# Row maxima and sums ahead of the masked rows' buffers: score rows and prologue 192 bytes further on in SBUF

## The chip, the cores and the metric

One core of a Trainium2 chip runs the kernel. The metric is the device time of one execution in microseconds; before the change it is 819.66 us, the median of three runs (818.82 to 819.75).

## The reference

A graph layer with a residual and a layer norm. There are N = 4096 nodes with D = 256 features, float32 throughout, and a boolean 4096 x 4096 adjacency matrix with about 1% ones.

```python
lQ, lK, lV = masked_x @ Wlq, x @ Wlk, x @ Wlv + blv
gQ, gK, gV = masked_x @ Wgq, x_bar @ Wgk, x_bar @ Wgv + bgv
es, eV = masked_x @ Wes, masked_x @ Wev + bev
local = where(adj, lQ @ lK.T * scale, -1e9)
m = max(local.max(axis=1), gQ @ gK.T * scale, es)
le, ge, ee = exp(local - m), exp(gQ @ gK.T * scale - m), exp(es - m)
den = le.sum(axis=-1) + ge + ee
res = le / den @ lV + ge / den * gV + ee / den * eV
out = layernorm(x + maximum(res, masked_x))
```

Here x_bar is the mean of x over the nodes, so the global and the "own" term are one number per row each.

## The kernel before

**Prologue (about 65 us).** Eight blocks of 512 rows of x are loaded, turned by TensorE, split into a high and a low part (`xs_hi`, `xs_lo`), and multiplied into keys (`kt_hi`, `kt_lo`) and values (`val`, high and low side by side). Each float32 product is made of three passes of TensorE (`three_passes`, L488 to L490): high by high, high by low, low by high.

**Main loop.** The 4096 rows of masked_x are 32 tiles of 128 rows. Two tiles are a pair: the even tile is `par` 0, the odd one `par` 1, with buffers `score0`/`score1`, `tops0`/`tops1`, `parts0`/`parts1`, `mt_hi0`/`mt_hi1`. Pairs 0, 1 and 15 are written out; pairs 2 to 14 are a loop on each engine. A tile is eight slots of 512 keys. In slot j TensorE makes the scores of the tile (six matmuls of 512 columns, weights `mt_hi`, `mt_lo`), then the weighted values of a block that lies `VALUE_LAG` = 6 slots back (twelve matmuls of 256 columns, weights `pt_hi`, `pt_lo`, L488 to L490 as well). So slots 0 to 5 work on the values of the tile two before, slots 6 and 7 on those of the tile before.

**What the other engines do in a slot.** VectorE adds the mask to the scores, writes them to `score` and puts the block's row maximum into a column of `tops` (L887). After slot 7 it reduces `tops` to the negated row maximum (L895). ScalarE then takes the exponentials of the two other terms from `tops` into `parts` (L708) and those of the row in four pieces of 1024 keys, in place in `score`, with each sum in a column of `parts` (L711). VectorE turns a piece in squares of 32 x 32 (L918, `score` to `turned`); SyncE stores it to DRAM (`spare`) and loads it back into `score` with the squares in their turned places (L337, L345), four DMAs of 128 KB for each piece. ScalarE copies a block of it, rounded, to `pt_hi` (L722); VectorE writes the rest, `score` minus `pt_hi`, to `pt_lo` (L925). TensorE needs both for the values of the next slot (`pe.wait_ge(pt_ready, u + 1)`, L609). GpSimd writes the next tile's mask bias into `score` (L428). Rows that are done get their residual and their norm on VectorE, through `own`, `acc`, `fin_in` and `y`.

**Order on VectorE in slot 0:** turn a piece of the previous tile (L918, waits for that piece's exponentials), mask the scores (L887), then the low part of the block that TensorE needs in slot 1 (L925).

**Addresses.** SBUF buffers lie one behind the other in the order in which they are declared, each rounded up to 32 bytes in a partition. `tops` has 10 floats (40 bytes, 64 rounded), `parts` 6 floats (24 bytes, 32 rounded); there are two of each, so 192 bytes. Prologue buffers (`x_in` to `xmean`) and the main loop's (`score` to `fin_in`) share one stretch.

Of the kernel before, what the change touches and what calls it, by code (L numbers as in the profile page):

```python
# [6 lines left out]
F32 = mybir.dt.float32  # L7
# [5 lines left out]
P = 128  # L13
# [6 lines left out]
BLOCKS = N // KEYS  # L20
SUB = KEYS // P
EDGES = (0, 2, 4, 6, 8)
PIECES = len(EDGES) - 1
# [87 lines left out]
def gnn_resnorm(nc, x, adj, masked_x, wlq, wlk, wlv, blv, wgq, wgk, wgv, bgv, wes, wev, bev, out):  # L111
# [15 lines left out]
    with ExitStack() as ctx:  # L127
        def sb(name, shape, dt, where=ctx):
            return where.enter_context(nc.sbuf_tensor(name, shape, dt))
# [19 lines left out]
        minus_half = small[:, 15:16]  # L149
        adj_in = sb("adj_in", [P, N], U8)  # L150
        m_in = sb("m_in", [P, C, 2, P], F32)
        mt_hi = [sb(f"mt_hi{k}", [P, C, P], F32R) for k in range(2)]
        mt_lo = [sb(f"mt_lo{k}", [P, C, P], F32R) for k in range(2)]

# [20 lines left out]
        xmean = sb("xmean", [P, C, P], F32, prep)  # L175
        prep.close()
        score = [sb(f"score{k}", [P, N], F32) for k in range(2)]
        tops = [sb(f"tops{k}", [P, 2 + BLOCKS], F32) for k in range(2)]
        parts = [sb(f"parts{k}", [P, PIECES + 2], F32) for k in range(2)]
        own = sb("own", [P, D], F32)  # L180
        by_gv = sb("by_gv", [P, D], F32)
        by_bev = sb("by_bev", [P, D], F32)
# [930 lines left out]
```

## Time and profile before

| what | value |
|---|---|
| median of 3 runs | 819.66 us (818.82 to 819.75) |
| the profiled execution | 821.08 us, its span 819.3 us |
| TensorE matmul busy | 803.5 us, 98% of the span |
| weight load busy | 727.1 us, 89% |
| VectorE busy | 658.8 us, 80% |
| ScalarE busy | 339.3 us, 41% |
| GpSimd busy | 254.5 us, 31% |
| DMA | 172.42 MB, mean 210 GB/s; the main queue's packets take 70.9% of 16 engines' span |
| granted TensorE clock, mean | 0.994 |

PE stands for TensorE's matmuls, PEld for its weight loads, DVE for VectorE, ACT for ScalarE, POOL for GpSimd, SP for SyncE. A row's time is from the start of the span. Ends of matmuls are modelled, so the pace of TensorE is read from one start to the next.

### The profile page before, as it was taken

The page shows a single profiled execution, that of the slowest core. Times are in us where ns is not written, and L with a number is a line of the kernel's source. Part 1 is how long each engine was busy: PE and PEld are TensorE (multiplying, and loading weights), DVE is VectorE, ACT ScalarE, POOL GpSimd, SP SyncE. Part 2 cuts the span into 40 slices and gives each one's busy share as a digit, 9 for nine tenths or more (in the row PEclk, how much of TensorE's full clock was granted, in tenths as well). Part 3 has the DMA queues.
Part 4 walks back from the last instruction along what each step waited for, and adds up shares of the span by engine and source line. Part 5 has one row for each costly group of instructions (what it writes and reads, how often), then busy time and mean ns, then how long its engine had stood idle before and what let it go on. Part 6 is the DMA issues. An engine that isn't in the chain of part 4 may idle for free.

```text
span 819.3 us, 16980 instructions
## 1 busy us (share of the span) xinstructions
PE 803.5 (98%) x5206; PEld 727.1 (89%) x5206; DVE 658.8 (80%) x1383; ACT 339.3 (41%) x594; POOL 254.5 (31%) x295
## 2 busy tenths in 40 slices
PE   7999999999999999999999999999999999999995
PEld 7897899999999999999999999998999999999985
DVE  3777878888888888888888888888888888888874
ACT  2441533344444443344444433344444433344451
POOL 0004233333332333333332333333332233333310
PEclk9999999999999999999999999999999999999998
DMA  7212587787878688786868788776877788787843
GB/s 225 77 51 52 180 252 233 224 245 218 228 205 245 198 254 247 225 236 214 230 206 243 200 248 250 224 240 215 228 211 233 212 236 250 231 239 223 253 121 115
DMA packets 154405, 172.42 MB, mean 210 GB/s; under 512 B 46992, under 2 KB 130064, under 8 KB 154384
## 3 DMA queue, kind: packets, MB, share of 16 engines
q1 hardware_dynamic: 154384, 172.15, 70.9%
q8 instruction: 11, 0.18, 0.1%
q14 instruction: 10, 0.08, 0.0%
HBM read 101.84 MB, written 70.25 MB: 210 GB/s over the span
## 4 chain that ended last, share of the span: by engine, by line
PE 93%; DVE 3%; DMA 2%; issue 1%; ACT 1%; SPq 1%; POOL 0%; POOLq 0%; DVEq 0%; ACTq 0%
PE ps L488 31%; PE ps L490 30%; PE ps L489 30%; DMA spare<-turned 1%; PE ps L510 1%; SPq L345 1%; DVE turned L918 0%; DVE v_sum L804 0%; PE ps L502 0%; DMA score<-spare 0%; DVE score L887 0%; ACT val L676 0%; ACT score L711 0%; PE ps L577 0%; ACT xs_hi L671 0%
## 5 line engine op out<-in xcount | busy, mean ns | idle before, releaser
L722 ACT ACTIVATE pt_hi<-score 128x512 fp32r<-128x512 f32 x252 | 158.7, 631 | 332.6 <-PE ps L490 290.3
L428 POOL TENSOR_SCALAR score<-adj_in 128x1024 f32<-128x1024 uint8 x128 | 135.8, 1061 | 513.3 <-DVE pt_lo L925 409.0
L488 PE MATMUL ps<-val,pt_hi 128*128 128x256 f32 x1024 | 287.2, 280 | 4.9 <-DVE pt_lo L925 4.7
L490 PE MATMUL ps<-val,pt_lo 128*128 128x256 f32 x1024 | 285.8, 279 | 0.0
L489 PE MATMUL ps<-val,pt_hi 128*128 128x256 f32 x1024 | 285.2, 278 | 0.0
L887 DVE CUSTOM_DVE_ANT_0 score<-ps,score 128x512 f32<-128x512 f32 x256 | 173.8, 680 | 89.7 <-PE ps L490 88.0
L488 PEld LDWEIGHTS ps<-val,pt_hi 128*128 128x128 f32 x1024 | 193.0, 188 | 18.0 <-DVE pt_lo L925 7.0
L489 PEld LDWEIGHTS ps<-val,pt_hi 128*128 128x128 f32 x1024 | 194.2, 190 | 10.3
L488 PE MATMUL ps<-kt_hi,mt_hi 128*128 128x512 f32 x512 | 202.9, 396 | 0.2 <-DVE mt_lo L768 0.2
L490 PE MATMUL ps<-kt_hi,mt_lo 128*128 128x512 f32 x512 | 202.3, 395 | 0.0
L489 PE MATMUL ps<-kt_lo,mt_hi 128*128 128x512 f32 x512 | 201.5, 394 | 0.0
L490 PEld LDWEIGHTS ps<-val,pt_lo 128*128 128x128 f32 x1024 | 193.0, 188 | 0.0
L925 DVE TENSOR_TENSOR pt_lo<-score,pt_hi 128x512 fp32r<-128x512 f32 x252 | 185.6, 737 | 8.1 <-ACT pt_hi L722 7.9
L918 DVE STREAM_TRANSPOSE turned<-score 128x1024 f32<-128x1024 f32 x126 | 156.2, 1239 | 21.1 <-ACT score L711 21.1
L711 ACT ACTIVATE score<-score,small 128x1024 f32<-128x1024 f32 x128 | 145.6, 1138 | 0.0
L490 PEld LDWEIGHTS ps<-kt_hi,mt_lo 128*128 128x128 f32 x512 | 96.2, 188 | 22.8
L488 PEld LDWEIGHTS ps<-kt_hi,mt_hi 128*128 128x128 f32 x512 | 96.2, 188 | 12.5 <-DVE mt_lo L768 0.7
L489 PEld LDWEIGHTS ps<-kt_lo,mt_hi 128*128 128x128 f32 x512 | 96.8, 189 | 11.7
L708 ACT ACTIVATE parts<-tops,small 128x2 f32<-128x2 f32 x32 | 9.4, 295 | 90.5 <-DVE small L895 90.5
L439 POOL TENSOR_SCALAR by_bev<-bev_all,parts 128x256 f32<-128x256 f32 x32 | 40.4, 1264 | 0.0
L437 POOL TENSOR_SCALAR by_gv<-gv,parts 128x256 f32<-128x256 f32 x32 | 30.0, 938 | 13.8 <-ACT parts L708 11.0
L444 POOL TENSOR_TENSOR by_gv<-by_gv,by_bev 128x256 f32<-128x256 f32 x32 | 23.6, 737 | 4.4
(98 smaller groups left out, 576.5 us busy)
## 6 DMA issues: line engine op xcount, KB each, us to landing
spare<-turned SPq DMA_DIRECT2D x126, 512.0 KB, 4.2
score<-spare SPq DMA_DIRECT2D x504, 128.0 KB, 3.6
adj_in<-in_adj_dram SPq DMA_DIRECT2D x64, 256.0 KB, 3.4
x_in<-in_x_dram SPq DMA_DIRECT2D x8, 512.0 KB, 3.5
m_in<-in_L_gnn_masked_x_dram SPq DMA_DIRECT2D x64, 64.0 KB, 2.8
fin_in<-in_L_gnn_masked_x_dram SPq DMA_DIRECT2D x32, 128.0 KB, 2.2
fin_in<-in_x_dram SPq DMA_DIRECT2D x32, 128.0 KB, 4.2
out_dram<-y SPq DMA_DIRECT2D x32, 128.0 KB, 2.9
```

The source lines that it names most:

```text
L428: gp.tensor_scalar(score[par][:, cols], adj_in[:, cols], -1.0, MASKED, ALU.add, ALU.mult).then_inc(bias_ready, 1)
L437: gp.tensor_scalar(by_gv[:], gv[:], parts[par][:, PIECES:PIECES + 1], None, ALU.mult).then_inc(gv_scaled, 1)
L439: gp.tensor_scalar(by_bev[:], bev_all[:], parts[par][:, PIECES + 1:PIECES + 2], None, ALU.mult).then_inc(bev_scaled, 1)
L444: gp.tensor_tensor(by_gv[:], by_gv[:], by_bev[:], ALU.add).then_inc(shared_ready, 1)
L488: pe.matmul(o, w_hi, m_hi, start=start, stop=False, skip_group_check=True)
L489: pe.matmul(o, w_hi, m_lo, start=False, stop=False, skip_group_check=True)
L490: return pe.matmul(o, w_lo, m_hi, start=False, stop=stop, skip_group_check=True)
L711: act.activation(score[par][:, cols], score[par][:, cols], ACT.Exp, bias=neg_max[par][:], accum_out=parts[par][:, piece:piece + 1]).then_i ...
L722: act.activation(by_squares(pt_hi[g % 2][:]), transposed(i, par, g, by_tensor_engine(i, par, g)), ACT.Copy).then_inc(pt_hi_ready, 1)
L887: dve.tensor_tensor_reduce(mine, ps[:, S_BANK + j % S_BANKS, :], mine, 1.0, LOWEST, ALU.add, ALU.max, tops[par][:, 2 + j:3 + j]).then_inc( ...
L918: dve.transpose(turned[:, piece].rearrange("p b (k q) -> p k b q", q=B), score[par][:, piece_keys(piece)].rearrange("p (k b q) -> p k b q" ...
L925: dve.tensor_tensor(by_squares(pt_lo[g % 2][:]), transposed(i, par, g, by_tensor_engine(i, par, g)), by_squares(pt_hi[g % 2][:].bitcast(F32)),
```

## The change

Two lines are moved up in the list of buffers; nothing else differs, and every engine's instructions are the same and stand in the same order.

```diff
@@ -149,6 +149,8 @@
         minus_half = small[:, 15:16]
         adj_in = sb("adj_in", [P, N], U8)
         m_in = sb("m_in", [P, C, 2, P], F32)
+        tops = [sb(f"tops{k}", [P, 2 + BLOCKS], F32) for k in range(2)]
+        parts = [sb(f"parts{k}", [P, PIECES + 2], F32) for k in range(2)]
         mt_hi = [sb(f"mt_hi{k}", [P, C, P], F32R) for k in range(2)]
         mt_lo = [sb(f"mt_lo{k}", [P, C, P], F32R) for k in range(2)]
 
@@ -175,8 +177,6 @@
         xmean = sb("xmean", [P, C, P], F32, prep)
         prep.close()
         score = [sb(f"score{k}", [P, N], F32) for k in range(2)]
-        tops = [sb(f"tops{k}", [P, 2 + BLOCKS], F32) for k in range(2)]
-        parts = [sb(f"parts{k}", [P, PIECES + 2], F32) for k in range(2)]
         own = sb("own", [P, D], F32)
         by_gv = sb("by_gv", [P, D], F32)
         by_bev = sb("by_bev", [P, D], F32)
```

Bytes in a partition at which the buffers start, in the two built programs:

| buffer | before | after | before, after: past a multiple of 256 |
|---|---|---|---|
| `tops0` | 197376 | 160512 | 0, 0 |
| `mt_hi0` (the other `mt` likewise) | 160512 | 160704 | 0, 192 |
| `x_in0`, `score0` | 164608 | 164800 | 0, 192 |
| `xs_hi0` | 172800 | 172992 | 0, 192 |
| `score1` | 180992 | 181184 | 0, 192 |
| `kt_hi`, `val` | 16512, 82048 | the same | 128, 128 |
| `m_in` | 158464 | the same | 0, 0 |
| `own`, `acc` | 197568, 200640 | the same | 192, 192 |
| `pt_hi0`, `turned`, `fin_in` | 202688, 210880, 227264 | the same | 192, 192 |

## Rows read from the trace of the kernel before

**Rows 1.** The page: span, TensorE's busy time, granted clock in 40 slices.
```profile
span 819.3 us, 16980 instructions
...
PE 803.5 (98%) x5206; PEld 727.1 (89%) x5206; DVE 658.8 (80%) x1383; ACT 339.3 (41%) x594; POOL 254.5 (31%) x295
...
PEclk9999999999999999999999999999999999999998
```

**Rows 2.** The page: the chain that ended last, share of the span.
```profile
PE 93%; DVE 3%; DMA 2%; issue 1%; ACT 1%; SPq 1%; POOL 0%; POOLq 0%; DVEq 0%; ACTq 0%
```

**Rows 3.** Stretches: length; PE, PEld, DVE busy on `pt_lo` alone; clock; DMA share, GB/s.
```profile
416.11:438.96 22.85, 8.85 (x32) 6.01 (x32) 5.93 (x8) 1.00 0.71 215
438.96:462.08 23.12, 8.98 (x32) 6.01 (x32) 5.94 (x8) 1.00 0.82 235
```

**Rows 4.** Timeline, an even tile's slots 0 and 1: start us, us, engine, what.
```profile
416.42 0.69 DVE L887 CUSTOM_DVE_ANT_0 score<-ps,score 128x512 f32<-128x512 f32 x1 [0.34 <-PE ps L490]
...
417.35 0.30 ACT L708 ACTIVATE parts<-tops,small 128x2 f32<-128x2 f32 x1 [2.54 <-DVE small L895]
417.56 1.14 ACT L711 ACTIVATE score<-score,small 128x1024 f32<-128x1024 f32 x1
...
418.91 1.25 DVE L918 STREAM_TRANSPOSE turned<-score 128x1024 f32<-128x1024 f32 x1 [0.61 <-ACT score L711]
...
420.67 0.69 DVE L925 TENSOR_TENSOR pt_lo<-score,pt_hi 128x512 fp32r<-128x512 f32 x1
...
421.41 0.40 PE L490 MATMUL ps<-kt_hi,mt_lo 128*128 128x512 f32 x1
421.42 0.19 PEld L488 LDWEIGHTS ps<-val,pt_hi 128*128 128x128 f32 x1
```

**Rows 5.** Timeline, the odd tile ahead of it, the same places.
```profile
393.30 0.69 DVE L887 CUSTOM_DVE_ANT_0 score<-ps,score 128x512 f32<-128x512 f32 x1 [0.27 <-PE ps L490]
...
397.62 0.69 DVE L925 TENSOR_TENSOR pt_lo<-score,pt_hi 128x512 fp32r<-128x512 f32 x1
...
398.30 0.40 PE L490 MATMUL ps<-kt_hi,mt_lo 128*128 128x512 f32 x1
398.36 0.19 PEld L488 LDWEIGHTS ps<-val,pt_hi 128*128 128x128 f32 x1
```

**Rows 6.** Groups by line and shape: busy us, mean ns; idle time before.
```profile
L488 PEld LDWEIGHTS ps<-val,pt_hi 128*128 128x128 f32 x1024 | 193.0, 188 | 18.0 <-DVE pt_lo L925 7.0
...
L488 PEld LDWEIGHTS ps<-kt_hi,mt_hi 128*128 128x128 f32 x512 | 96.2, 188 | 12.5 <-DVE mt_lo L768 0.7
...
L768 DVE TENSOR_TENSOR mt_lo<-m_in,mt_hi 128x256 fp32r<-128x256 f32 x32 | 13.6, 426 | 1.1
...
L955 DVE TENSOR_TENSOR acc<-acc,fin_in 128x256 f32<-128x256 f32 x31 | 13.0, 419 | 0.0
...
L671 ACT ACTIVATE xs_hi<-ps 128x512 fp32r<-128x512 f32 x16 | 9.4, 595 | 3.7 <-PE ps L510 3.7
...
L925 DVE TENSOR_TENSOR pt_lo<-ps,pt_hi 128x512 fp32r<-128x512 f32 x4 | 2.8, 688 | 2.2 <-ACT pt_hi L722 2.2
...
L722 ACT ACTIVATE pt_hi<-ps 128x512 fp32r<-128x512 f32 x4 | 2.4, 599 | 8.5 <-PE ps L602 8.5
```

**Rows 7.** Line L925, 390 to 400 us: ns, lowest, median, highest; first, last start.
```profile
L925 DVE TENSOR_TENSOR pt_lo<-score,pt_hi x4: 685/686/1125, 390.5 to 400.0; 128x512 fp32r<-128x512 f32 x4
```

**Rows 8.** DMA queue, packets, MB, share of 16 engines: 28.5 to 31.5 us (a load of `x_in`).
```profile
q1 hardware_dynamic: 528, 0.52, 56.8%
```

**Rows 9.** The same view, 418.5 to 420.0 us (a load of `fin_in`).
```profile
q1 hardware_dynamic: 144, 0.13, 25.8%
```

**Rows 10.** Timeline: a copy of ScalarE that waits for a landing, and its reader.
```profile
431.81 0.63 ACT L722 ACTIVATE pt_hi<-score 128x512 fp32r<-128x512 f32 x1 [2.43 <-DMA score<-spare]
...
433.64 0.69 DVE L925 TENSOR_TENSOR pt_lo<-score,pt_hi 128x512 fp32r<-128x512 f32 x1
```

**Rows 11.** The chain that ended last, in order of time, at the end of the program.
```profile
804.97 2.95 DMA score<-spare
```

## The prediction

> **What bounds the kernel now.** I read the page's busy times first: matmuls cover 803.5 of 819.3 us, at a clock granted at its upper level in nearly every slice [rows 1]. The chain that ended last says the same: 93% of it is TensorE [rows 2]. Busy matmuls can hide a slow pace, so I then looked at the two halves of one pass of the loop. They have the same work, yet the stretch from 416.11 takes 22.85 us and the next one 23.12 us [rows 3]; in the second one the 32 matmuls and 32 weight loads on `pt_lo` are the same in number, the loads are as long (6.01 us both), and the matmuls come out 0.13 us longer. The difference of 0.27 us recurs in all thirteen passes of the loop.
>
> The timeline tells where it starts. In slot 1 TensorE needs `pt_lo` of a block that VectorE makes at the end of slot 0. In the even tile VectorE's L925 ends at 420.67 + 0.69 = 421.36, the weight load starts at 421.42, which is 0.01 us after the matmul ahead of it started (421.41): that is how far apart they are all through the loop, so TensorE did not wait [rows 4]. In the odd tile L925 ends at 397.62 + 0.69 = 398.31, the load starts at 398.36, and the matmul ahead of it had started at 398.30: the load came 0.06 us after it, some 0.05 us late [rows 5]. From there on the odd tile's matmuls are further apart, until slot 7. This wait stands in each of the thirteen odd tiles in the loop and in no even one. Why so small a wait leaves a slower pace behind it the trace does not say; that it does is what rows 3 and 5 show together.
>
> So the kernel stands **at an edge**. From the end of L925 to the load are 0.05 us where TensorE waits [rows 5] and 0.06 us where it doesn't [rows 4]: an even tile has about 0.01 us to spare. What comes before is one chain of 5.00 us from L887 at 416.42 to the load at 421.42 [rows 4]: the last masking (L887), the row maximum (L895), ScalarE's L708 and the first piece of L711, VectorE's turning of it (L918), one more masking, L925. In the odd tile the same chain takes 398.36 - 393.30 = 5.06 us [rows 5]. All of these touch `score` or `tops`, which the change moves. An address that costs 0.01 us here would count; elsewhere it would not.
>
> **The change part by part.** No instruction is added, removed or put elsewhere, so nothing passes another thing in a queue, and no wait is added. What may change is how long an instruction or a transfer on a moved buffer takes. By the table of addresses, `score`, `mt` and the prologue go from a multiple of 256 bytes to 192 past one; `tops` and `parts` stay at such multiples or at a smaller one of 32; the rest stays. The trace of before has buffers of both kinds, so each engine can be asked.
>
> *TensorE's weights.* `mt_hi` lies at 0 past a multiple of 256, `pt_hi` at 192; loads from both take 188 ns [rows 6]. Moved by 192, `mt` costs 0. The moving operands `kt` and `val` are not moved. Matmuls that read moved data (turning x, the sixteen turnings of `score` in the first and last tile) are few; I put them at 0.
>
> *VectorE.* With all operands at 0, 256 columns take 426 ns (L768); with all at 192 they take 419 ns (L955) [rows 6]. L925 with its source in `score` (0) and `pt_hi` (192) takes 686 ns in the median [rows 7], and 688 ns where the source is PSUM and no SBUF address of the kind is in play [rows 6]. So neither the place nor two operands at different places shows. Bound for an instruction that is moved: -7 to 0 ns; I take 0, as the rows of L925 are the same operation. Of the chain, L887 twice, L918 and L925 are touched: -28 to 0 ns.
>
> *ScalarE.* 512 columns from PSUM into `xs_hi` (at 0) take 595 ns, into `pt_hi` (at 192) 599 ns [rows 6]; the two differ in their pattern too. Bound for L711: -4 to +4 ns; I take 0. It is once on the chain. Elsewhere ScalarE, busy 41% [rows 1], hides it.
>
> *GpSimd.* It writes `score` from `adj_in`; no row has the same operation into another place. It is busy 31% [rows 1] and not on the chain: 0. If that cover were gone it would show as a wait of L887 for L428.
>
> *The landings.* DMAs write `score` and `x_in`. A load into `x_in` (at 0) is 528 packets, 512 of them of 1 KB, in 0.568 x 3.0 us x 16 engines = 27.3 us, or 53 ns for each of the large [rows 8]. A load into `fin_in` (at 192) is 144 packets, 128 of 1 KB, in 0.258 x 1.5 x 16 = 6.2 us, or 48 ns for each [rows 9]. Both counts charge the small packets to the large. The unaligned one is not dearer: bound -5 to 0 ns for each of 504 x 128 packets, and I take 0. The Trainium skill, page "DMA: Bandwidth & Descriptors", section "How a descriptor splits into AXI transactions", speaks against this change: transactions start at multiples of 256 bytes, and a descriptor that starts off one pays for the bytes ahead of it. It speaks of reads; taken for these stores, 1024 bytes from 192 on would be 38 beats in place of 32, and 48 ns would become an estimated 57 ns. The trace disagrees: 48 ns is what such packets take already [rows 9].
>
> Even a dearer landing would be covered in the loop: where ScalarE waits for one, its copy ends at 432.44 and the VectorE instruction that reads it starts at 433.64, 1.2 us later, as VectorE waits for scores [rows 10]. The cover is gone in the last tile alone, where one landing of 2.95 us is on the path [rows 11]. By that page's count the four DMAs of a piece, 32 packets for each engine, would add 32 x 9 ns = 0.3 us there; the total would be 820.0 us.
>
> **Sum.** On the chain: VectorE -28 to 0, ScalarE -4 to +4, together -32 to +4 ns, value taken 0. Against it stand the two edges: about +10 ns and the even tiles begin to wait; about -50 ns and the odd ones cease. Neither bound reaches its edge. Everything else is 0. The profiled execution would stay at 821.08 us (span 819.3 and 1.8 us around it); it was 1.4 us, 0.17%, above the median of the three runs, so in their terms I forecast **819.7 us**, no change.
>
> **The rivals.**
> 1. *Slower: the even tiles tip over the edge.* One mechanism, at one place: L887, L711, L918 or L925 gets dearer by its new address, and `pt_lo` for slot 1 comes over 0.01 us later in the even tiles. The point from which it decides is that 0.01 us. Each of the thirteen even tiles of the loop would then run like the odd ones: 13 x 0.27 = 3.5 us, or 823.2 us; with the even tiles of the pairs on either side of the loop 15 x 0.27 = 4.1 us, 823.8 us. For it: how close the edge is, and that the bound for ScalarE (+4 ns) takes up nearly half of it. Against it: no row at 192 is dearer by that much.
> 2. *Faster: the odd tiles get away from the wait.* The chain gets about 0.05 us shorter there, and 13 x 0.27 = 3.5 us are saved: 816.2 us. For it: VectorE's bound is below zero. Against it: all four VectorE instructions together reach -28 ns, not -50.
> 3. *The change doesn't do what it says.* The buffers could have stayed because of rounding; the built addresses show that they moved by just 192, so I give this nothing. That it changes nothing in time is the forecast itself.
>
> **How the numbers follow.** 0.2% (1.6 us) is about what a measurement of this kernel can tell from no change. Forecast 0.80, rival 1 0.12, rival 2 0.08; these are the chances of same, slower and faster too. Rival 1 gets more than rival 2, since its edge is five times nearer. The forecast's own range is 819.66 us plus or minus 0.2%, 818.0 to 821.3 us: it holds the runs of before (818.82 to 819.75) and the landing's 0.3 us. The two rivals together are the 2 in 10 that may be left out, so this is the range.
>
> **What would show it.** Right: the profile of the changed kernel has L925 at 686 ns, L711 at 1.14 us, L918 at 1.24 to 1.25 us, weight loads from `mt` at 188 ns, packets into `score` as before, and stretches of 22.85 and 23.12 us by turns, the load of slot 1 0.01 us behind its matmul in even tiles and 0.06 us in odd ones. Wrong on the slower side: 23.1 us for both halves, with that load late in even tiles as well. Wrong on the faster side: 22.85 us for both. Wrong in another way: TensorE's waits for `pt_lo` elsewhere in the loop, or longer waits of ScalarE for landings with L925 late behind them, or another pace of matmuls where nothing waits.

## The result and the profile after

The changed kernel takes **817.03 us** (median of 16 runs, 815.72 to 818.9) against 818.87 us of the kernel before beside it (16 runs, 817.24 to 820.71): a ratio of **0.9978, 95% interval 0.997 to 0.9985**, that is 1.84 us or 0.22% faster. In the terms of the prediction, 0.9978 x 819.66 is 817.9 us, just below its range. The profiled execution took 817.23 us, its span 815.4.

The page of the changed kernel (the lines that answer to [rows 1, 2, 6, 7], and the main DMA queue):

```profile
span 815.4 us, 16980 instructions
...
PE 799.1 (98%) x5206; PEld 721.7 (89%) x5206; DVE 658.9 (81%) x1383; ACT 339.1 (42%) x594; POOL 253.4 (31%) x295
...
q1 hardware_dynamic: 154384, 172.15, 75.5%
...
PE 93%; DVE 3%; DMA 2%; issue 1%; ACT 1%; SPq 1%; POOL 0%; POOLq 0%; DVEq 0%; ACTq 0%
...
L925 DVE TENSOR_TENSOR pt_lo<-score,pt_hi 128x512 fp32r<-128x512 f32 x252 | 185.7, 737 | 8.6 <-ACT pt_hi L722 8.4
L918 DVE STREAM_TRANSPOSE turned<-score 128x1024 f32<-128x1024 f32 x126 | 156.3, 1240 | 21.0 <-ACT score L711 21.0
L711 ACT ACTIVATE score<-score,small 128x1024 f32<-128x1024 f32 x128 | 145.6, 1137 | 0.0
...
L488 PEld LDWEIGHTS ps<-kt_hi,mt_hi 128*128 128x128 f32 x512 | 96.1, 188 | 13.3 <-DVE mt_lo L768 0.7
```

VectorE's and ScalarE's instructions last what they lasted (their means before were 737, 1239 and 1138 ns), and a weight load from the moved `mt` still takes 188 ns. What moved: matmuls are busy 4.4 us less, weight loads (overlaps counted once) 5.4 us less, and the main queue's share went from 70.9% to 75.5%.

From here on a pass is the eight slots of one tile, half of what the prediction calls a pass, and a slow half is such a pass with the matmuls further apart. Two passes, an even tile and the odd one after it, read as in [rows 3]:

```profile
599.73:622.52 22.79, 8.83 (x32) 6.01 (x32) 5.93 (x8) 1.00 0.79 220
622.52:645.33 22.81, 8.83 (x32) 6.00 (x32) 5.94 (x8) 1.00 0.86 241
```

Both halves are now shorter than the *fast* half before, 22.80 us against 22.85. The slow half, 23.12, is not there; of the thirteen odd tiles of the loop one alone still has it (23.08). The timeline shows an odd tile's wait first, then TensorE in one slot, from the last value matmul of one slot to the first of the next:

```profile
396.00 0.69 DVE L925 TENSOR_TENSOR pt_lo<-score,pt_hi 128x512 fp32r<-128x512 f32 x1
...
396.67 0.40 PE L490 MATMUL ps<-kt_hi,mt_lo 128*128 128x512 f32 x1
...
396.74 0.19 PEld L488 LDWEIGHTS ps<-val,pt_hi 128*128 128x128 f32 x1
...
418.26 0.28 PE L490 MATMUL ps<-val,pt_lo 128*128 128x256 f32 x1
418.37 0.39 PE L488 MATMUL ps<-kt_hi,mt_hi 128*128 128x512 f32 x1
418.60 0.40 PE L489 MATMUL ps<-kt_lo,mt_hi 128*128 128x512 f32 x1
418.83 0.39 PE L490 MATMUL ps<-kt_hi,mt_lo 128*128 128x512 f32 x1
419.06 0.40 PE L488 MATMUL ps<-kt_hi,mt_hi 128*128 128x512 f32 x1
419.30 0.39 PE L489 MATMUL ps<-kt_lo,mt_hi 128*128 128x512 f32 x1
419.53 0.40 PE L490 MATMUL ps<-kt_hi,mt_lo 128*128 128x512 f32 x1
419.76 0.28 PE L488 MATMUL ps<-val,pt_hi 128*128 128x256 f32 x1
```

The odd tile still waits: its load starts 0.07 us behind the matmul ahead of it, against 0.06 before [rows 5]. So nearly all the slow halves went although the wait stayed. And the six score matmuls follow one another in 419.76 - 418.37 = 1.39 us. Where nothing waits, the trace's starts, to the nanosecond, give these intervals from one matmul to the next:

| | six score matmuls, ns | sum | twelve value matmuls, sum | pass |
|---|---|---|---|---|
| before | 226 230 233 241 233 235 | 1.398 us | 1.369 us | 22.853 us |
| after | 226 236 231 236 231 235 | 1.395 us | 1.365 us | 22.800 us |

The values lose their 4 ns in the last interval, ahead of the next slot's first score matmul: 117 to 118 ns before, 113 to 114 after. A slot is 7 ns shorter, and seven slots 47 ns. Ahead of the last slot stand six matmuls on `we`, whose weights are `mt` as well: 717 ns before, 707 or 708 after. The last slot itself takes 2 to 3 ns more, and a pass comes out 53 ns shorter.

**Where the time went.** The 28 passes from tile 3 to tile 30 took 643.26 us in the profile before (120.23 to 763.49) and 639.00 in the one after (120.32 to 759.32). Of these 4.26 us the faster rhythm is 28 x 0.053 = 1.5 us. The rest, 2.8 us, is slow halves in the main: 643.26 - 28 x 22.853 = 3.4 us of them before, 639.00 - 28 x 22.800 = 0.6 us after, of which one slow half is 0.28 us and smaller delays of 13 to 60 ns are the rest. Why the medians differ by 1.84 us and these two profiles by 3.85 us the first two experiments tell.

### The profile page after: what moved, and what is told of

Same layout as the page of the kernel before. It is cut to its first block, busy times and chain, and to the rows that moved or that the text cites. A ratio compares the mean times of both kernels' runs of the same rounds, so it can differ in the third digit from the quotient of the medians.

```text
span 815.4 us, 16980 instructions
## 1 busy us (share of the span) xinstructions
PE 799.1 (98%) x5206; PEld 721.7 (89%) x5206; DVE 658.9 (81%) x1383; ACT 339.1 (42%) x594; POOL 253.4 (31%) x295
## 3 DMA queue, kind: packets, MB, share of 16 engines
q1 hardware_dynamic: 154384, 172.15, 75.5%
## 4 chain that ended last, share of the span: by engine, by line
PE 93%; DVE 3%; DMA 2%; issue 1%; ACT 1%; SPq 1%; POOL 0%; POOLq 0%; DVEq 0%; ACTq 0%
PE ps L488 30%; PE ps L489 30%; PE ps L490 30%; DMA spare<-turned 1%; PE ps L510 1%; SPq L345 1%; DVE turned L918 0%; DVE v_sum L804 0%; PE ps L502 0%; DMA score<-spare 0%; DVE score L887 0%; ACT val L676 0%; ACT score L711 0%; PE ps L577 0%; ACT xs_hi L671 0%
## 5 line engine op out<-in xcount | busy, mean ns | idle before, releaser
L887 DVE CUSTOM_DVE_ANT_0 score<-ps,score 128x512 f32<-128x512 f32 x256 | 173.4, 678 | 85.4 <-PE ps L490 83.5
L925 DVE TENSOR_TENSOR pt_lo<-score,pt_hi 128x512 fp32r<-128x512 f32 x252 | 185.7, 737 | 8.6 <-ACT pt_hi L722 8.4
L918 DVE STREAM_TRANSPOSE turned<-score 128x1024 f32<-128x1024 f32 x126 | 156.3, 1240 | 21.0 <-ACT score L711 21.0
L711 ACT ACTIVATE score<-score,small 128x1024 f32<-128x1024 f32 x128 | 145.6, 1137 | 0.0
```

What stands on the lines that cost most here:

```text
L711: act.activation(score[par][:, cols], score[par][:, cols], ACT.Exp, bias=neg_max[par][:], accum_out=parts[par][:, piece:piece + 1]).then_i ...
L887: dve.tensor_tensor_reduce(mine, ps[:, S_BANK + j % S_BANKS, :], mine, 1.0, LOWEST, ALU.add, ALU.max, tops[par][:, 2 + j:3 + j]).then_inc( ...
L918: dve.transpose(turned[:, piece].rearrange("p b (k q) -> p k b q", q=B), score[par][:, piece_keys(piece)].rearrange("p (k b q) -> p k b q" ...
L925: dve.tensor_tensor(by_squares(pt_lo[g % 2][:]), transposed(i, par, g, by_tensor_engine(i, par, g)), by_squares(pt_hi[g % 2][:].bitcast(F32)),
```

## The experiments

The theory: the new place of `mt` changes TensorE's rhythm, and nothing else that was moved matters. Rival A: the new place of `score` does it, by the chain from L887 to L925, so that fewer waits leave a slow half behind. Rival B: the two profiles differ by chance and the address does nothing.

**e1 and e2: both kernels again, unchanged.**

> The kernel before, unchanged, once more. In the changed kernel's profile two things differ from the profile of before: every pass without a wait is 22.80 us in place of 22.85 us (twelve matmuls of values end 4 ns earlier, six of scores 3 ns), and the odd passes of the loop lost the slower pace of 118 ns for a matmul of values. Theory A (addresses): the 22.85 us comes with the addresses, so it stands here again, within 0.01 us, and the time is within 0.1% of before. Theory B (executions differ whatever the kernel): 22.80 us or something between shows here too. On the slower pace of the odd passes: if it is a matter of the execution, some odd passes here run at 114 ns; if of the addresses, all thirteen run at 118 ns again.

> The changed kernel, unchanged, once more. Theory A (addresses): passes without a wait take 22.80 us again and the time is 1.6 to 2.0 us (0.2%) under before. Theory B (executions differ): 22.85 us can show, and the time can be the same as before. The odd passes of the loop: mostly at 114 ns if the addresses decide, any mixture if the execution does.

Measured: e1 818.38 us against 818.2 of the kernel before (ratio 1.0, 0.9992 to 1.0009); e2 816.57 us (0.9981, 0.9972 to 0.999). The timeline of e1, the same places:

```profile
396.79 0.69 DVE L925 TENSOR_TENSOR pt_lo<-score,pt_hi 128x512 fp32r<-128x512 f32 x1
...
397.47 0.40 PE L490 MATMUL ps<-kt_hi,mt_lo 128*128 128x512 f32 x1
...
397.53 0.19 PEld L488 LDWEIGHTS ps<-val,pt_hi 128*128 128x128 f32 x1
...
416.27 0.28 PE L490 MATMUL ps<-val,pt_lo 128*128 128x256 f32 x1
416.38 0.39 PE L488 MATMUL ps<-kt_hi,mt_hi 128*128 128x512 f32 x1
416.61 0.39 PE L489 MATMUL ps<-kt_lo,mt_hi 128*128 128x512 f32 x1
416.84 0.40 PE L490 MATMUL ps<-kt_hi,mt_lo 128*128 128x512 f32 x1
417.07 0.40 PE L488 MATMUL ps<-kt_hi,mt_hi 128*128 128x512 f32 x1
417.31 0.40 PE L489 MATMUL ps<-kt_lo,mt_hi 128*128 128x512 f32 x1
417.55 0.40 PE L490 MATMUL ps<-kt_hi,mt_lo 128*128 128x512 f32 x1
417.78 0.28 PE L488 MATMUL ps<-val,pt_hi 128*128 128x256 f32 x1
```

The block takes 417.78 - 416.38 = 1.40 us, in the intervals of the table's first line, while e2 repeats the second line (passes of 22.800). So the rhythm belongs to the kernel, and rival B falls. The slow halves don't: in e1 the odd tiles wait as before, the load 64 to 65 ns behind its matmul, and **none** of the thirteen is slow; in the profile before all thirteen were, with 60 to 61 ns. That is why that profile (span 819.3) was longer than e1's (816.6), and why the 2.8 us of slow halves between the two profiles can't be put down to the change by these profiles.

**e3: the score rows alone; e4: the weights alone.** In e3 the small tensors stand behind `mt`, so that `mt` stays at 0 and `score` and the prologue go to 192. In e4 the 64 bytes of `small` go behind `mt_lo`: `adj_in`, `m_in` and `mt` start 64 bytes earlier (`mt` at 192), and `score` stays. Of these, the changed kernel moves `mt` alone.

```diff
 e3
         mt_lo = [sb(f"mt_lo{k}", [P, C, P], F32R) for k in range(2)]
+        tops = [sb(f"tops{k}", [P, 2 + BLOCKS], F32) for k in range(2)]
+        parts = [sb(f"parts{k}", [P, PIECES + 2], F32) for k in range(2)]
...
         score = [sb(f"score{k}", [P, N], F32) for k in range(2)]
-        tops = [sb(f"tops{k}", [P, 2 + BLOCKS], F32) for k in range(2)]
-        parts = [sb(f"parts{k}", [P, PIECES + 2], F32) for k in range(2)]
 e4
         gv = sb("gv", [P, D], F32)
-        small = sb("small", [P, 16], F32)
...
         mt_lo = [sb(f"mt_lo{k}", [P, C, P], F32R) for k in range(2)]
+        small = sb("small", [P, 16], F32)
```

> One part of the change alone: tops and parts stand between mt and the prologue, so score and the prologue lie 192 bytes further on and mt does not move. If the weights' place (mt) makes the matmuls faster: 22.85 us for a pass without a wait, time as before within 0.1%. If score's place does it (through less traffic beside TensorE's reads): 22.80 us, and 1.6 to 2.0 us under before.

> The other part alone: the 64 bytes of small stand behind mt, so adj_in, m_in and mt lie 64 bytes earlier, which puts mt at 192 past a multiple of 256 as in the changed kernel; score, the prologue and all behind stay. If the weights' place makes the matmuls faster: 22.80 us for a pass without a wait and 1.6 to 2.0 us under before. If score's place does it: 22.85 us, time as before within 0.1%.

Measured: e3 819.1 us, ratio 1.0011 (1.0002 to 1.0019); e4 818.94 us, 1.0005 (0.9996 to 1.0014). Neither is faster. The main queue of e3 on its page:

```profile
q1 hardware_dynamic: 154384, 172.15, 75.1%
```

Two passes of e4, read as in [rows 3]:

```profile
463.92:486.72 22.80, 8.83 (x32) 6.01 (x32) 5.94 (x8) 1.00 0.77 226
532.38:555.46 23.08, 8.95 (x32) 6.01 (x32) 5.94 (x8) 1.00 0.79 235
```

The new place of `score` makes the landings dearer (75.1% as against 70.4% in e1, 71.3% in e4) and leaves the passes at 22.85: rival A falls as the sole cause. The new place of `mt` gives passes of 22.80. But in e4's profile eight of the thirteen odd tiles have a slow half, where e2's has one, and that takes the gain back. So the theory is half right: the rhythm goes with `mt`; the time is that rhythm plus however many slow halves an execution has. And "nothing else matters" is wrong: e4 (0.9996 to 1.0014) lies clear of e2 (0.9972 to 0.999), so as long as the waits stand, the changed kernel's gain needs the move of `score` beside that of `mt`. The profiles show it as fewer slow halves; by what means is not shown. To price the address alone, the waits have to go.

**e5 to e7: the wait taken out.** In slot 0 VectorE makes the low part (L925) before it masks the scores (L887), in the kernel before (e5), in the changed one (e6) and in e4 (e7):

```diff
+                elif j == 0:
+                    if exists(gi):
+                        weights_lo(gi, gpar, g)
+                    if exists(i):
+                        mask_scores(i, par, j)
                 else:
```

> The kernel before, and in slot 0 of each tile VectorE makes the low part that TensorE needs in slot 1 (L925) ahead of the masking (L887): TensorE's wait for it goes, in every tile of the loop. Theory (two separate things: a pace set by the address of mt, and a slower pace into which a pass falls after a wait of some lengths): no pass of the loop at 118 ns for a matmul of values, all at 22.85 us, and less spread between executions; the time is at the lower end of the kernel before, 0.5 to 1.5 us under its median. Rival (the slower pace has nothing to do with that wait): some odd passes still at 118 ns, the same median and spread as before.

> The changed kernel with the same edit in VectorE's order. Theory: every pass of the loop at 22.80 us, and 31 x 0.053 = 1.6 us under the kernel before with the same edit (e5), with 2.2 to 3 us under the median of before. Rival: slower passes remain.

> The kernel of e4 (mt alone at 192 past a multiple of 256) with the same edit in VectorE's order. Theory: e4 gave back in slower passes after the wait what the matmuls' pace gained; without the wait it has 22.80 us in every pass and the time of e6, 1.6 us under e5. Rival (score's place is needed for the gain): the time of e5.

| | us | ratio to before | every pass of the loop |
|---|---|---|---|
| e5 (`mt` 0) | 817.78 | 0.9985 (0.9977 to 0.9994) | 22.853 us |
| e6 (`mt` 192, `score` 192) | 815.91 | 0.9965 (0.9952 to 0.9978) | 22.800 us |
| e7 (`mt` 192, `score` 0) | 814.32 | 0.9956 (0.9939 to 0.9973) | 22.800 us |

The timeline of e5, an odd tile:

```profile
396.56 0.65 DVE L925 TENSOR_TENSOR pt_lo<-score,pt_hi 128x512 fp32r<-128x512 f32 x1
...
397.13 0.68 DVE L887 CUSTOM_DVE_ANT_0 score<-ps,score 128x512 f32<-128x512 f32 x1
...
397.82 0.19 PEld L488 LDWEIGHTS ps<-val,pt_hi 128*128 128x128 f32 x1
```

`pt_lo` is ready at 396.56 + 0.65 = 397.21, 0.61 us before the load, and no pass of the loop is slow in any of the three. So the wait does bring on slow halves at these addresses: most plainly in e7 against e4, where eight became none (e5 alone would not tell, as e1 had none with the wait). With it gone, `mt` at 192 is worth 0.002 of 818.9 us, 1.6 us (e6 against e5; the two intervals touch at 0.9978 and 0.9977), and 53 ns for each of about 31 passes are 1.6 us too. That is most of the 1.84 us of the change. With `mt` moved and `score` not (e7 against e5) the medians differ by more, 3.46 us, but the passes don't: the 28 from tile 3 to 30 take 638.40 us in e6 and in e7, against 639.89 in e5. The rest lies outside them; in the fourteen profiles the first of them starts anywhere from 117.9 to 119.7 us. Between e6 and e7 the intervals overlap, and so do those of e3 and e1: what dearer landings cost is not settled, beyond about 0.1%.

**e8 and e9: `mt` at 64.** Only `parts` goes ahead of `mt`, and `tops` behind it (`score` at 192). e9 has the edit of e5 too.

```diff
         m_in = sb("m_in", [P, C, 2, P], F32)
+        parts = [sb(f"parts{k}", [P, PIECES + 2], F32) for k in range(2)]
         mt_hi = [sb(f"mt_hi{k}", [P, C, P], F32R) for k in range(2)]
         mt_lo = [sb(f"mt_lo{k}", [P, C, P], F32R) for k in range(2)]
+        tops = [sb(f"tops{k}", [P, 2 + BLOCKS], F32) for k in range(2)]
```

> As the changed kernel, but parts alone stands ahead of mt and tops behind it: mt is moved by 64 bytes in place of 192, score and the prologue by 192 as in the changed kernel. If what counts is that mt leaves the multiple of 256: passes without a wait take 22.80 us. If a place 64 past is like 0: 22.85 us. Another length says that the place within 256 bytes sets the pace by steps.

> mt moved by 64 bytes (e8) and VectorE's L925 ahead of L887 in slot 0 (e5). Theory (the place of mt sets the pace of the score matmuls; the wait for pt_lo brings the slower passes): every pass of the loop at 22.69 us, as in e8 where none was slow, so 31 x 0.165 = 5.1 us under e5 in the loop; some 812.5 us, 0.8% under before. Rival: e8's 22.69 us hung on its waits, and the time is that of e6 or e7.

Measured: e8 815.08 us, 0.9957 (0.9942 to 0.9972), its passes in the loop 22.67 to 22.73, with five slow ones of 23.09 to 23.10; e9 **812.8 us, 0.9941 (0.9929 to 0.9953)**, every pass of the loop 22.687. The timeline of e9:

```profile
424.46 0.39 PE L488 MATMUL ps<-kt_hi,mt_hi 128*128 128x512 f32 x1
424.68 0.39 PE L489 MATMUL ps<-kt_lo,mt_hi 128*128 128x512 f32 x1
424.91 0.39 PE L490 MATMUL ps<-kt_hi,mt_lo 128*128 128x512 f32 x1
425.14 0.39 PE L488 MATMUL ps<-kt_hi,mt_hi 128*128 128x512 f32 x1
425.37 0.39 PE L489 MATMUL ps<-kt_lo,mt_hi 128*128 128x512 f32 x1
425.60 0.39 PE L490 MATMUL ps<-kt_hi,mt_lo 128*128 128x512 f32 x1
425.83 0.28 PE L488 MATMUL ps<-val,pt_hi 128*128 128x256 f32 x1
```

The block takes 425.83 - 424.46 = 1.37 us, 20 ns less than in the changed kernel; the values after it take 6 ns more (1.371), so a slot gains 14 ns. This is the fastest version of the study. It beats both kernels: its interval ends at 0.9953, that of the changed kernel begins at 0.997.

**e10 to e12: the other distances.** All three have the edit of e5, so nothing waits. e10: `tops` ahead of `mt`, `parts` behind it (`mt` 128, `score` 192). e11: `parts` ahead of `mt`, `tops` behind `pt_lo` (`mt`, `score` and `pt` 64). e12: `small` ahead of `kt_hi` (`kt` and `val` 192, `mt` and `score` 0, `pt` 192).

```diff
 e10
+        tops = [sb(f"tops{k}", [P, 2 + BLOCKS], F32) for k in range(2)]
         mt_hi = [sb(f"mt_hi{k}", [P, C, P], F32R) for k in range(2)]
         mt_lo = [sb(f"mt_lo{k}", [P, C, P], F32R) for k in range(2)]
+        parts = [sb(f"parts{k}", [P, PIECES + 2], F32) for k in range(2)]
 e11
+        parts = [sb(f"parts{k}", [P, PIECES + 2], F32) for k in range(2)]
         mt_hi = [sb(f"mt_hi{k}", [P, C, P], F32R) for k in range(2)]
...
         pt_lo = [sb(f"pt_lo{k}", [P, KEYS], F32R) for k in range(2)]
+        tops = [sb(f"tops{k}", [P, 2 + BLOCKS], F32) for k in range(2)]
 e12
+        small = sb("small", [P, 16], F32)
         kt_hi = sb("kt_hi", [P, C, N], F32R)
...
         gv = sb("gv", [P, D], F32)
-        small = sb("small", [P, 16], F32)
```

> The same with mt moved by 128 bytes. No theory gives the length of a pass here: 22.85 us if only 64 bytes matter to a multiple of 128, 22.69 to 22.80 us if every place off the multiple of 256 is better. It is asked for the law of the address alone.

> As e9, and pt_hi and pt_lo (the weights of the value matmuls) from 192 to 64 past a multiple of 256 too (tops stands behind them; score, own to y move along). If the weights' place sets the pace of the matmuls in general: twelve matmuls of values take another time than the 1.365 to 1.37 us that they take at 192. If it is a matter of the scores alone: 1.37 us, and the time of e9.

> The kernel of e5 with mt where it was before, and keys and values (kt, val, with ident, we, bev_all and gv) 64 bytes further on: small stands ahead of them. If the distance between the weights' and the moving operand's places counts (mt less kt: 128 before, 64 in the changed kernel, modulo 256; here 64): a pass takes 22.80 us, as in the changed kernel, where it is not the values that change it. If the place of mt alone counts: the six matmuls of scores keep their 1.398 us.

Measured, beside the others without a wait (distances are of starts, modulo 256 bytes):

| | `mt` - `kt` | six score matmuls | `pt` - `val` | value matmul, most intervals | pass of the loop | us, ratio |
|---|---|---|---|---|---|---|
| e9 | 192 | 1.375 us | 64 | 114 ns | 22.687 us | 812.8, 0.9941 (0.9929 to 0.9953) |
| e6 | 64 | 1.395 | 64 | 114 | 22.800 | 815.91, 0.9965 (0.9952 to 0.9978) |
| e5 | 128 | 1.398 | 64 | 114 | 22.853 | 817.78, 0.9985 (0.9977 to 0.9994) |
| e10 | 0 | 1.387 | 64 | 118 | 23.08 | 823.93, 1.0069 (1.0056 to 1.0082) |
| e11 | 192 | 1.373 and 1.385 by turns | 192 | 113 and 118 by turns | 22.648 and 23.058 | 818.5, 1.0002 (0.9994 to 1.0011) |
| e12 | 64 | 1.405 | 0 | 116 to 121 | 23.287 | 829.57, 1.0138 (1.0123 to 1.0153) |

Two passes in a row of e11, read as in [rows 3]:

```profile
235.01:258.07 23.06, 8.92 (x32) 5.99 (x32) 5.89 (x8) 1.00 0.80 222
258.07:280.72 22.65, 8.84 (x32) 6.00 (x32) 5.89 (x8) 1.00 0.84 237
```

The clock is at its upper level in both (1.00), the loads are as long, and `pt_lo` is ready 0.54 us or more ahead; yet one pass is 0.41 us longer. e10 has the slow rhythm in every pass with `pt_lo` 0.63 to 0.71 us ahead. So the slow half is not the wait's cost: it is a second rhythm of the value matmuls, 118 ns in place of 113 or 114, which TensorE can also hold with no wait at all. A wait can tip it there. With no wait the rhythm changes across the six matmuls on `we` between slots 6 and 7: in e11 the twelve value matmuls take 1.415 us in slots 0 to 6 of an even tile and 1.360 in its slot 7, in an odd tile the other way round; in e10 slot 7 is the only one at 1.365, the other seven take 1.413 to 1.414. Which addresses let TensorE stay out of the slow rhythm these runs tell case by case, not by a rule.

In e12 `mt` lies where it lay in e5 and `kt` was moved, and five of the six score intervals are those of the changed kernel (236 236 231 236 231 235). That speaks for the distance of the two operands, not for a place of its own; it is one comparison, and the intervals of the value matmuls ahead of it changed too. The distance isn't all: at 192 the block takes 1.375 us in e9 and 1.385 in the even tiles of e11, at 64 it takes 1.395 in e6 and 1.405 in e12, so the rhythm of the values around it counts as well.

## Why the prediction missed, point by point

**The step that failed** is the one on TensorE's weights: "Moved by 192, `mt` costs 0". Its row was read rightly, since the loads last 188 ns before and after [rows 6]; it was the wrong row. The length of a weight load, which lies beside a matmul, does not say how soon the next matmul starts. On TensorE, 93% of the chain, that interval is the price, and the section on the profile before had itself said that the pace is read from starts. The term taken as 0 measures -7 ns for each slot, 53 ns for a pass, 1.6 us in all (e6 against e5). That is 0.23% of a pass, and it is nearly the whole result.

**VectorE, ScalarE, GpSimd: right.** L925, L918 and L711 last the same to within 1 ns. L887 came to 678 ns in the mean, before 680.

**The landings: wrong in size, right in effect.** 0 was taken for each packet. The queue's share rose by 4.6 points, that is 0.755 x 815.4 - 0.709 x 819.3 = 35 us for each engine. The rule of the Trainium skill that the prediction set aside, page "DMA: Bandwidth & Descriptors", section "How a descriptor splits into AXI transactions", gave an estimated 9 ns x 4032 packets = 36 us. The trace agrees with it in size, though not packet by packet: by that rule every such packet would be dearer, and the median one is not. The comparison of `x_in` with `fin_in` [rows 8, 9] was no test of it: `x_in` lies at 192 now, and a load of it that runs by itself is no dearer, 55.0% where it was 56.8% (28.5 to 31.5 us of the changed kernel):

```profile
q1 hardware_dynamic: 528, 0.52, 55.0%
```

So the dearer landing shows in the program as a whole, where stores and loads run together, and in the mean of all 83072 packets of 1 KB, of which 504 x 128 = 64512 land in `score`: 59.9 ns before, 65.5 after, with the median at 46 ns both times. They make up 29 of the 35 us for each engine. Why some packets are dearer and most are not stays open. The cover that the prediction named [rows 10] held: e3's passes are as long as e1's. At the end, where it named no cover, the chain of the changed kernel has this in place of [rows 11]:

```profile
801.02 3.20 DMA score<-spare
```

That is 0.25 us more, and the prediction had put 0.3 us there by the Trainium skill's count. The other profiles bear it out in the main: this landing takes 3.13 to 3.27 us in the seven with `score` at 192, 2.90 to 3.02 in five of the six with `score` at 0, and 3.17 in the sixth (e1).

**The edge: half right.** That a late `pt_lo` can leave a slower pace behind it is shown by e7 against e4, and in the profile before the slower pace starts in the very slot of the wait. That it does so "in each of the thirteen odd tiles" was read from a single execution: the same kernel, with waits of 60 to 61 ns in one profile and 64 to 65 in another, had thirteen slow halves and none. The 3.5 us that rival 1 would add and rival 2 save thus belong to that execution, not to the kernel.

**The rivals.** Rival 1, slower, did not come, but its edge is real: in e8, where the score block is 20 ns shorter, all thirteen even tiles wait (the load 30 to 46 ns behind its matmul), and one of them is slow. Rival 2 named 816.2 us and both halves at 22.85 us, nearest to the changed kernel's 817.03 us as it stands (in the prediction's terms, 817.9 us, it is as far off as the forecast), but by a mechanism that is not there: the odd tiles' load is 72 to 80 ns behind its matmul after the change, where it was 60 to 61, probably since TensorE comes to it sooner, its slots being shorter. What came was the last item of the list of signs, "another pace of matmuls where nothing waits", to which no price and no chance had been given.

**What stays open.** Which waits tip the value matmuls: with 60 ns they did in one profile, with 64 ns not in another, with 72 to 80 ns once in each profile of the changed kernel, in e4 with 77 or 78 ns all eight times and with 75 or 76 not once. The length alone does not decide: of the six waits of 77 or 78 ns in the changed kernel's first profile one left a slow half. And why the distance of two operands sets the rhythm; only steps of 64 bytes were tried, and most of the distances of `pt` and `val` were tried together with other moves.

## What to carry to other kernels

Where TensorE is the bound, judge a change of addresses by the interval from one matmul's start to the next in a stretch without waits; the length of the loads from the moved weights (188 ns in both) and the busy share (98% in both) do not show it. A pad of some tens of bytes ahead of the weights is then worth a trial of its own: in this kernel the steps tried without the wait (e5 to e7, e9 to e12) span 812.8 to 829.6 us with the same instructions in the same order. Small waits can take such a gain back, as in e4, so they are best taken out first. And a pattern read from one execution, however regular within it, needs a second execution before a time is built on it.

## What was not expected of the hardware

- In kernels with the same instructions in the same order (e9, e10, e6, e5), six score matmuls follow one another in 1.375, 1.387, 1.395 or 1.398 us, as `mt` starts 192, 0, 64 or 128 bytes (modulo 256) past `kt`. Where the value matmuls have another rhythm the block differs by some 10 ns at the same distance (e11, e12).
- TensorE has two rhythms for the same value matmuls at a granted clock of 1.00: 113 to 114 ns and 118 ns. In e11 whole passes take them by turns, 22.65 and 23.06 us.
- With `score` and `x_in` at 192 bytes past a multiple of 256 the packets of 1 KB took 65.5 ns in the mean, with both at 0 they took 59.9 ns, the median 46 ns both times; none of the difference reached the passes (22.85 us in e1 and in e3).
